# A graph-transformer layer with routed experts on one core: row counts taken from running sums, a first hidden layer begun on 500 of 625 columns, zero products in waits of the routing, a permutation used row by row

## The edit

**Counts.** `z` loses its column of ones. The count of a row is `cum[:, :, N] - cum[:, :, 0]`, clamped and inverted once for all tiles by three DVE instructions behind line 695; `A_ready` then goes to 6, for which SP's expert loads wait.

**Joining.** The transposes of A wait for the third `yT` part to have left its bank (`y_left`, 3) instead of for the whole of `yT`. Copies 0, 1, 2 and 4 of the seven go to ACT, 3, 5 and 6 stay on DVE. DVE adds the rest to `xb` before the count product is done, takes one tile wholly before the next, and waits for the root inside it. PE transposes tile t - 2 behind the product of tile t, and tile 3 right after the loop.

**Hidden layer.** The products of k = 0 and 1 for columns 0 to 499 are issued when four tiles are there; the last tile is transposed behind them, then come their columns 500 to 624. Their Gelu is two instructions each. The bank pairs of the first layer change places. In the second layer k = 0 starts on the half of `x2nT` that is there.

**Routing.** The gate's bias is a column added by the copy out of PSUM, which is cut into two parts (250 and 375 columns) so that the first two tiles' sums start after the first; the separate addition goes. `eq`, the triangle and the ones become bfloat16. Sums run one place late (`ahead`), so that one subtraction goes. PE waits for each of the five tiles of the permutation rather than for all. 12 products of zeros, 128 x 512 in bfloat16, stand in PE's list: 2 behind the gate, 4 behind the tile sums, 6 behind the ranks.

```diff
+            step(nc.vector.tensor_tensor(cnt[:, :], cum[:, :, N], cum[:, :, 0], ALU.subtract))
+            step(nc.vector.tensor_scalar(cnt[:, :], cnt[:, :], 2.0, None, ALU.max))
+            nc.vector.reciprocal(cnt[:, :], cnt[:, :]).then_inc(A_ready, 1)
...
-            pe.wait_ge(y_ready, 4)
+            pe.wait_ge(y_left, 3)
             for s in range(T):
                 for t in range(T):
                     ins = nc.tensor.transpose(at_block(s, t), A[:, t, TP * s:TP * (s + 1)], ident[0:TP, 0:TP])
                 ins.then_inc(AT_ps, 1)
...
             for n, (counts, blocks) in enumerate(at_parts()):
-                dve.wait_ge(AT_ps, min(n + 1, T))
-                nc.vector.tensor_copy(counts, blocks).then_inc(AT_copied, 1)
+                if n not in ACT_AT:
+                    dve.wait_ge(AT_ps, min(n + 1, T))
+                    nc.vector.tensor_copy(counts, blocks).then_inc(AT_copied_v, 1)
...
+            pe.wait_ge(x2T_ready, T - 1)
+            first_hidden(0, 0)
+            pe.wait_ge(x2_ready, T)
+            first_hidden(1, 0)
+            x2_transposed(T - 1)
             pe.wait_ge(x2T_ready, T)
             hidden(0)
             gate(1)
-
-            pe.wait_ge(lgT_copied, 1)
-            for t in range(T):
-                ins = mm(ps[0:TP, 4, E * t:E * (t + 1)], lgT[:, TP * t:TP * (t + 1)], part_sum[:, :],
+            kept_busy(2)
+
+            for t in range(T):
+                pe.wait_ge(lgT_copied, 1 if t < 2 else 2)
+                ins = mm(ps[0:TP, 6, E * t:E * (t + 1)], lgT[:, TP * t:TP * (t + 1)], part_sum[:, :],
                          start=True, stop=True)
             ins.then_inc(lg_ps, 1)
+            kept_busy(4)
...
+            def kept_busy(n):
+                for _ in range(n):
+                    mm(ps[:, 3, :], zeros[:, 0:P], zeros[:, :], start=True, stop=True)
...
             pe.wait_ge(xs_ready, 1)
-            pe.wait_ge(perm_ready, T)
             for c in range(KC):
                 for lo, hi in SPLIT:
                     for n in range(3 * T):
+                        if c == 0 and lo == 0 and n < T:
+                            pe.wait_ge(perm_ready, n + 1)
```

More of the change, by code:

```diff
@@ L516, in _, with root_of, x2T_copy @@
                                      bias=sc2_col[0:TP, :]).then_inc(g_ready, 1)
-            for t in range(T):
+            for n, (counts, blocks) in enumerate(at_parts()):
+                if n in ACT_AT:
+                    act.wait_ge(AT_ps, min(n + 1, T))
+                    nc.scalar.copy(counts, blocks).then_inc(AT_copied_a, 1)
+            def root_of(t):
                 act.wait_ge(var2_ready, t + 1)
                 nc.scalar.activation(rstd[:, t:t + 1], rstd[:, t:t + 1], ACT.Sqrt).then_inc(std2_ready, 1)
-            for t in range(T):
+            def x2T_copy(t):
                 act.wait_ge(x2T_ps, t + 1)
                 nc.scalar.copy(x2nT[:, :, TP * t:TP * (t + 1)], x2T_bank(t)).then_inc(x2T_ready, 1)
+            root_of(0)
+            root_of(1)
+            for t in range(2, T):
+                x2T_copy(t - 2)
+                root_of(t)
+            x2T_copy(T - 2)
+            x2T_copy(T - 1)
             act.wait_ge(in_gate, 48)
@@ L528, in hidden @@
                     act.wait_ge(f_ps, again * KH + k + 1)
-                    nc.scalar.activation(hT[:, k, :], psf[:, 1024 * (k % 2):1024 * (k % 2) + N], ACT.Gelu,
-                                         bias=b1_sb[:, k:k + 1]).then_inc(h_ready, 1)
+                    at = f_at(again, k)
+                    if not again and k < 2:
+                        for n, (lo, hi) in enumerate(EARLY_SPLIT):
+                            ins = nc.scalar.activation(hT[:, k, lo:hi], psf[:, at + BANK * n:at + BANK * n + hi - lo],
+                                                       ACT.Gelu, bias=b1_sb[:, k:k + 1])
+                    else:
+                        ins = nc.scalar.activation(hT[:, k, :], psf[:, at:at + N], ACT.Gelu, bias=b1_sb[:, k:k + 1])
+                    ins.then_inc(h_ready, 1)
             hidden(0)
@@ L1010, in _, with x2_transposed @@
                 ins.then_inc(AT_ps, 1)
+            def x2_transposed(t):
+                pe.wait_ge(xn2_ready, t + 1)
+                if t >= 4:
+                    pe.wait_ge(x2T_ready, t - 3)
+                for c in range(KC):
+                    ins = nc.tensor.transpose(x2T_bank(t)[:, c], x2n[:, t, P * c:P * (c + 1)], ident[0:TP, 0:TP])
+                ins.then_inc(x2T_ps, 1)
             pe.wait_ge(in_wproj, 16)
+            pe.wait_ge(y_ready, 4)
             for t in range(T):
@@ L1020, in _ @@
                 for c in range(KC):
-                    mm(ps[0:TP, b2, 0:C], yT[:, c, own], wproj_sb[:, c, :], start=False, stop=(c == KC - 1))
+                    ins = mm(ps[0:TP, b2, 0:C], yT[:, c, own], wproj_sb[:, c, :], start=False, stop=(c == KC - 1))
+                ins.then_inc(rest_ps, 1)
                 if t == 0:
-                    pe.wait_ge(AT_copied, 7)
+                    pe.wait_ge(AT_copied_a, 4)
+                    pe.wait_ge(AT_copied_v, 3)
+                    pe.wait_ge(A_ready, T + 1)
@@ L1024, in _ @@
                 for s in range(T):
-                    ins = mm(ps[0:TP, b, 0:C + 1], AT[:, s, own], z[:, s, :], start=(s == 0), stop=(s == T - 1))
+                    ins = mm(ps[0:TP, b, 0:C], AT[:, s, own], z[:, s, :], start=(s == 0), stop=(s == T - 1))
                 ins.then_inc(rp_ps, 1)
-            for t in range(T):
-                pe.wait_ge(xn2_ready, t + 1)
-                if t >= 4:
-                    pe.wait_ge(x2T_ready, t - 3)
-                for c in range(KC):
-                    ins = nc.tensor.transpose(x2T_bank(t)[:, c], x2n[:, t, P * c:P * (c + 1)], ident[0:TP, 0:TP])
-                ins.then_inc(x2T_ps, 1)
+                if t >= 2:
+                    x2_transposed(t - 2)
@@ new lines, in _, with first_hidden @@
+            x2_transposed(T - 2)
+            def first_hidden(k, part):
+                lo, hi = EARLY_SPLIT[part]
+                at = f_at(0, k) + BANK * part
+                for c in range(KC):
+                    ins = mm(psf[:, at:at + hi - lo], w1_sb[:, c, P * k:P * (k + 1)], x2nT[:, c, lo:hi],
+                             start=(c == 0), stop=(c == KC - 1))
+                if part:
+                    ins.then_inc(f_ps, 1)
+            def kept_busy(n):
+                for _ in range(n):
+                    mm(ps[:, 3, :], zeros[:, 0:P], zeros[:, :], start=True, stop=True)
@@ L1037, in hidden @@
             def hidden(again):
                 for k in range(KH):
+                    at = f_at(again, k)
                     if k >= 2:
                         pe.wait_ge(h_ready, again * KH + k - 1)
+                    if not again and k < 2:
+                        first_hidden(k, 1)
+                        continue
+                    if again and k == 0:
+                        for c in range(KC):
+                            pe.wait_ge(xsT_ready, c + 1)
+                            for lo, hi in SPLIT:
+                                ins = mm(psf[:, at + lo:at + hi], w1_sb[:, c, 0:P], x2nT[:, c, lo:hi],
+                                         start=(c == 0), stop=(c == KC - 1), skip_group_check=True)
+                        ins.then_inc(f_ps, 1)
+                        continue
```

107 lines of the change are left out of this document (57 added, 50 removed).

## What the kernel has to compute

```python
# graph part: mean over in-edges, two linear maps
aggr = segment_sum(xn[src], dst) / maximum(counts, 1)[:, None]
gnn  = aggr @ W_l.T + xn @ W_r.T + b_r
x = x + gnn + taylor_attention(xn)          # 8 heads, out @ Wproj.T + bproj
# FFN part: each node goes to one of 8 experts
xf = layernorm(x)
H = gelu(xf @ W1 + b1)                       # 256 -> 1024
probs = softmax(H @ Wg + bg); assign = argmax(probs)
out = sum over e of where(assign == e, probs[:, e] * (H @ Wd[e] + bd[e]), 0)
x = x + out
```

## Where the time went without the edit

| | us |
|---|---|
| median of 3 runs | 296.65 |
| the runs | 296.65, 295.58, 296.81 |
| the profiled execution: its time | 295.67 |
| its span, first to last instruction | 293.9 |
| mean granted TensorE clock, of full speed | 0.946 |

### Profiler output for the unedited kernel

How to read it: one execution, slowest core, us unless ns; L and a number is a source line. 1 busy time by engine, 2 the same in 40 slices (tenths; PEclk the granted TensorE clock), 3 DMA queues, 4 the chain that set the end, 5 groups by cost and what they waited for, 6 DMA issues and landing times.

```text
span 293.9 us, 4747 instructions
## 1 busy us (share of the span) xinstructions
PE 250.4 (85%) x1455; PEld 153.6 (52%) x1456; DVE 144.1 (49%) x407; ACT 153.7 (52%) x225; POOL 21.0 (7%) x38
## 2 busy tenths in 40 slices
PE   8699599878898976888879978995599989999991
PEld 3348275545444442222258864553255557888880
DVE  3997979991989907561144669102700021111110
ACT  3899444899999996788820002533014433332100
POOL 6000000000000005000000000000340000000231
PEclk9999799999999998999999995998599995999999
DMA  4740000000000000399400000000023000000011
GB/s 132 265 151 0 3 2 2 2 6 2 4 0 4 2 2 2 119 424 423 182 2 1 0 0 0 2 0 0 21 72 90 0 0 2 1 0 0 18 35 35
DMA packets 6040, 14.76 MB, mean 50 GB/s; under 512 B 2855, under 2 KB 3922, under 8 KB 4862
## 3 DMA queue, kind: packets, MB, share of 16 engines
q1 hardware_dynamic: 4590, 12.42, 11.4%
q0 software_dynamic: 1280, 1.31, 1.7%
q10 hardware_dynamic: 144, 0.66, 0.5%
HBM read 13.07 MB, written 1.30 MB: 49 GB/s over the span
## 4 chain that ended last, share of the span: by engine, by line
PE 60%; DVE 26%; ACT 7%; issue 3%; DMA 2%; POOL 0%; DVEq 0%
PE ps L1113 15%; PE ps L1051 13%; DVE mem L593 11%; PE ps L971 6%; PE ps L882 6%; ACT qk_sb L515 5%; PE ps L1025 4%; DVE mem L596 3%; PE ps L1090 3%; DMA edges_sb<-in_edges 2%; PE ps L1019 1%; PE ps L1021 1%; PE ps L884 1%; PE ps L1100 1%; DVE qk_sb L662 1%
## 5 line engine op out<-in xcount | busy, mean ns | idle before, releaser
L446 ACT ACTIVATE mem<-ids_m,half_src 125x628 bf16<-125x628 f16 x109 | 79.1, 814 | 7.8 <-PE ps L906 4.3
L882 PE MATMUL ps<-mem 125*128 125x501 bf16 x160 | 48.1, 382 | 10.6 <-issue 7.0
L593 DVE TENSOR_SCALAR mem<-node_ids,dst_f 125x628 bf16<-125x628 f16 x160 | 51.1, 376 | 0.0
L1113 PE MATMUL ps<-mem 128*125 x192 | 44.3, 395 | 0.0
L1113 PEld LDWEIGHTS ps<-mem 128*125 128x125 f32 x192 | 37.7, 197 | 6.8 <-issue 0.7
L1051 PE MATMUL ps<-xnT,w_sb 128*128 128x512 f32 (+1 forms) x128 | 38.0, 457 | 1.3 <-ACT xnT L538 0.8
L884 PE MATMUL ps<-mem 125*128 125x126 bf16 x160 | 35.4, 221 | 0.0
L515 ACT ACTIVATE qk_sb<-ps,sc_col 125x626 f32<-125x626 f32 (+1 forms) x40 | 29.1, 779 | 6.7 <-PE ps L971 6.7
L882 PEld LDWEIGHTS ps<-mem 125*128 x160 | 15.9, 100 | 30.1 <-issue 18.0
L1051 PEld LDWEIGHTS ps<-xnT,w_sb 128*128 128x128 f32 x128 | 20.8, 201 | 18.7 <-issue 17.7
L815 DVE SCALAR_TENSOR_TENSOR row<-ps,row 125x256 f32 x12 | 5.8, 484 | 38.9 <-PE ps L1113 38.9
(11 more groups left out here) (187 smaller groups left out, 267.9 us busy)
## 6 DMA issues: line engine op xcount, KB each, us to landing
mem<-in_wd SPq DMA_DIRECT2D x8, 1024.0 KB, 13.1
w_sb<-in_w SPq DMA_DIRECT2D x1, 1024.0 KB, 8.6
wqkv_sb<-in_w_qkv SPq DMA_DIRECT2D x1, 768.0 KB, 4.2
x_all<-in_x ACTq DMA_DIRECT2D x1, 640.0 KB, 4.8
row<-rows_sorted SPq DMA_DIRECT2D x1, 579.7 KB
wlr_sb<-in_w_lr SPq DMA_DIRECT2D x1, 512.0 KB, 5.9
bqk_all<-in_b_qk SPq DMA_DIRECT2D x1, 256.0 KB, 5.1
wproj_sb<-in_w_proj SPq DMA_DIRECT2D x1, 256.0 KB, 6.5
```

Source lines behind the costliest of these rows:

```text
L446: ins = nc.scalar.activation(oh[:, g % OHB, 0, j, :], ids_m1[:, :], ACT.Sign, bias=half_src[:, g * GC + j:g * GC + j + 1])
L593: ins = nc.vector.tensor_scalar(oh[:, g % OHB, 1, j, :], node_ids[:, :], dst_f[:, col:col + 1], None, ALU.is_equal)
L882: mm(psf[:, bass.ds(first * BANK, TW + 1)], node_of, oh[:, buf, 0, j, 0:TW + 1], start=False, stop=False, skip_group_check=True)
L1113: ins = mm(ps[0:TP, b, 0:C], hT_step[:, b, k, :], wd_sb[:, bass.ds(e, 1), k, :], start=(k == 0), stop=(k == KH - 1))
```

## Expected

PE's own work was taken to set the time from 151 to 243 us. Terms from -2.57 to +1.7 summed to -5.99, taking 295.67 to 289.7; 0.4 added gave 290.1 us, range 287.0 to 293.6.

## On the chip

The kernel now needs 3.3% less time.

| | median us | runs |
|---|---|---|
| before | 296.73 | 296.65, 295.58, 296.81, 297.97 |
| changed | 286.62 | 286.28, 286.53, 286.71, 287.99 |

The ratio is 0.967, 95% interval 0.962 to 0.972: 10.1 us faster. I forecast 290.1 with a range of 287.0 to 293.6, so the sign and the order were right and the size was not: 6.5 us were forecast against a median of 296.65.

A forecast was written before the change was run, and what follows sets the result against it.

The forecast's parts named there:

- Start of the transposes: Joining: transposes of A no longer wait for DVE's last part of yT, -1.18 us.
- copies: Joining: seven copies of transposed counts shared by ACT and DVE, else late by the 1.18 gained; -0.23 us.
- transposes between the products: Joining: transposes of tiles 0 and 1 now stand ahead of the last count product, +0.6 us.
- gate to permutation: Routing, gate's end to first permutation product: five savings in copy, bias, ranks, subtraction and tile wait, -2.57 us.
- permutation: Permutation products run at full clock if the zeros keep it, first five following DVE; -1.93 us.
- second layer's start: Second hidden layer: its first half block covers PE's wait for ACT's copy, -0.73 us.
- The open table load: Last count product to third hidden block: Gelu table load no longer hidden, early start still gains, -1.65 us net.
- The clock at this place: Clock falls near the Gelu table load, before the third hidden block, instead of before the early products; +1.7 us.
- rival B: No clock fall at the Gelu table, or a shorter stall: 288.4 us; chance 0.2.
- from 243 us on nothing is changed: Bias products and experts, after 243 us: time the same in both kernels, 0 us.
- Rival A: Routing: zeros do not keep the clock, permutation gives back up to 1.9 us, 293.2 us; chance 0.2.
- Rivals D and E: D: gain given back later, about 296 us, chance 0.05. E: joining's tiles run one after another, 298.2, chance 0.03.

The follow-up runs named there:

- the kernel before with all zeros: Kernel before the change plus only zero products, 35 in all, in PE's waits of joining, routing and behind the second layer; median 289.79 us.
- second profile: The changed kernel, unchanged, run once more with a profile; median 287.34 us over 6 executions.
- the execution of 297.79 us: The kernel before the change, unchanged, profiled once more; 297.79 us.

## Looking back

### Why the prediction was wrong

**The schedule's terms were right in size.** Start of the transposes, copies, transposes between the products, gate to permutation, permutation, second layer's start: the sum of them was forecast to 0.3 us per stage, and three were measured by themselves (1.13 for 1.18, 0.34 for 0.23, 1.12 for 1.24). One reason given was wrong: the copies on DVE would not have been late by the whole 1.18, as I wrote, since DVE began the first of them 0.8 us behind the first transpose in the kernel before (152.00 after 151.19) and 0.9 us behind it in the run with all copies on DVE (151.88 after 150.99).

**The open table load was right.** I forecast the third block's Gelu 12.15 after the last count product, that is its first product at 9.7, with the load open and PE idle about 2.2 us ahead of it. Measured 9.42, with 1.92 idle. The load early gave back 1.27. I did not draw the conclusion: at full clock the old order needs 8.83 (the kernel before with all zeros, 175.01 to 183.84), so the early start was no gain of schedule at all but a loss of 0.6. My -1.65 was the difference to a 13.8 that contained the clock's 2.5.

**The clock at this place was right in kind:** a fall at 183.35 in the first profile, 3.41 us long, as the +1.7 said. The second profile has none there, as rival B.

**The step that failed** is "from 243 us on nothing is changed", and with it the base of the sum. I took the low stretches of one execution as a fixed property of the old kernel, priced anew only those in the stages that the diff touches, and left 6.8 us of low clock at 241.5 in both kernels. In the first profile of the changed kernel there was none, and the stretch from the first bias product to the end of the experts took 44.31 us instead of 47.40; in its second 3.4 us were low, and it took 45.98. By my own list of signs (the time after 243 us another than before by more than a microsecond) that alone made the prediction wrong. Then I added 0.4 us for executions slower than the profiled one. That was no way to treat it: 15 of the 56 executions of the old kernel are 3 us or more quicker than the profiled one, 32 slower, and the zeros, which I priced at -2.03 in the permutation, gave 5.0 by medians when put alone into the routing of the old kernel. Of these, 2.0 in the permutation and 0.5 ahead of it are shown by the traces. The other 2.5 stay open: no profile shows an execution of the unchanged old kernel in its quicker cluster.

By how much the sum missed is in part luck. The first four executions of the changed kernel have a median of 286.62, just outside my range; all ten have 287.2, just inside. The base was as much a draw: one execution of the slower cluster.

**Rival A** (zeros fail to hold the clock) is out: twelve of twelve profiles with them keep it in the routing, none of five without. **Rival C** (transposes count as idle, the early products run slow) did not occur in the changed kernel's profiles. Among the variants of the changed kernel the clock fell ahead of the hidden layer only where the early products were taken out and nothing put in their place. On transposes the execution of 297.79 us says more than I had: the clock was low from 151.68, PE did nothing but transposes from 151.49 to 156.09, and the clock rose at 155.10, among them. The Trainium skill, "TensorE: Matmul & The Clock Gate" (Part 4), says a transpose does not count as busy in the same way; here the trace disagrees: the clock rose at the end of a stretch of 3.42 us in which PE was busy with nothing but transposes of 125 x 125 in float32. The profile does not show whether these ran in the mode that the page describes. **Rivals D and E** left no trace; between the tiles of the joining PE never waited.

The change as a whole, by medians of all executions: some 3 us of schedule (289.79 with zeros alone to 286.6 or 287.2), some 6.5 us of clock. The 3 us can be read stage by stage, since two profiles are alike in their clock, with 3.4 us low at the start of the experts and nothing else from 150 us to their end: the kernel before with all zeros (290.39 us) and the second of the changed kernel (287.35 us).

| stretch | before, all zeros | changed | difference |
|---|---|---|---|
| last value product's end to first transpose | 1.13 | 0.01 | -1.12 |
| to the last count product's end | 22.70 | 22.80 | +0.10 |
| to the third hidden block | 8.83 | 9.43 | +0.60 |
| to the end of the gate | 16.75 | 16.78 | +0.03 |
| to the first permutation product | 7.65 | 5.65 | -2.00 |
| to the second layer | 8.90 | 8.36 | -0.54 |
| to the end of the experts | 64.95 | 64.74 | -0.21 |

The routing and the earlier transposes are the whole gain of schedule. The stretch with the early products is 0.6 longer than before, and without them it would be 8.1. The zeros hold the clock in the routing. That the early products hold it ahead of the hidden layer rests on one profile without them.

### What to carry to other kernels

Before an edit is priced, split the time of each stage into what it takes at full clock and what the clock adds, and treat the second as a chance of each execution, over several profiles; a single profile gives one draw. In a chain of short DVE and ACT steps between two blocks of products, zero products in PE's waits cost nothing when they end before the wait does. Here, by the medians of all executions, they were worth more than all reordering; beside executions that had escaped the falls they were worth little. And before work is started early, look for what it must hand over to next: the last tile's transposes behind the early products and an activation table load with a wait on it ate the whole head start.

### What I had not expected of the hardware

- The same program took 288.75 to 298.77 us, in two clusters with a gap of 2.6 us, at a granted clock of 0.973 to 0.929. What decides between them is open.
- Low stretches of all 17 traces that end before the program's end lasted 3.4, 6.8 or 10.2 us.
- The clock fell at 235.5 us with PE idle for only 0.2 of the ten us before, behind 2.42 us of products with 8-row weights; what caused it is open.
- On bfloat16 operands of 125 x 40 DVE took the same 0.20 us as on float32 (one-hot rows of the routing, lines 788 to 798).
